# New order of the steps of the layer passes on four engines

### What does this kernel compute?

```python
x = attn_layer(shift_tokens(x), Wqkv[i], q_scale[i], k_scale[i], Wo[i]) + x
x = ffn_layer(shift_tokens(x), ln_g[i], ln_b[i], W1[i], b1[i], W2[i], b2[i]) + x
```

### What does the change do?

All four lists are written anew; no function, wait, bank or buffer changes, and no step is added or taken away. In the cyclic order of a pass:

- TensorE: score 0 and nturn 1 go ahead of rows, out 1 ahead of hid 0. Project 0 goes ahead of down, and score 3 behind down. out 2 goes behind project 2 and out 3 behind project 4. Mix 0 and vo go behind project 6, sums 0 behind project 8, mix 1 ahead of project 9, mix 3 ahead of project 13. sums 2 goes ahead of spread 0, spread 1 behind xturn 0, sums 3 ahead of spread 2, xturn 1 behind it.
- VectorE: keyed 3 goes ahead of rstd, mask 0 and max 0 ahead of gain and newton 1. rotate 0 goes behind mask 2; psum 0 and psum 1 stand ahead of rotate 1. flip 0, mask 3 and max 3 go behind rotate 2, psum 2 behind flip 1, psum 3 ahead of rotate 7, flip 2 behind it.
- ScalarE: new goes ahead of square 0, exp 2 behind square 3, x1 behind square 4, exp 3 behind square 5, z copies 0 to 3 behind square 6. Squares 10 and 11 go ahead of z copy 8, z copies 12 to 14 ahead of nrows, z copy 15 behind center.
- GpSimd: the normalising of the first tiles (pnorm 0 and pnorm 1) goes ahead of scale 2, which now lies behind adds 0 and 1. lower 3 is next, and scale 3 goes ahead of pnorm 2. pnorm 3 stays between adds 5 and 6.

```diff
@@ -71,41 +71,40 @@
 TENSOR_STEPS = [
-    ("spread", 1, 1), ("sums", 2, 1), ("xturn", 0, 1), ("mean", 0, 3), ("xturn", 1, 1), ("spread", 2, 1),
-    ("sums", 3, 1), ("var", 0, 3), ("spread", 3, 1), ("out", 0, 2), ("rows", 0, 3), ("nturn", 1, 1), ("score", 0, 1),
-    ("hid", 0, 3), ("out", 1, 2), ("score", 1, 1), ("hid", 1, 3), ("score", 2, 1), ("hid", 2, 3), ("score", 3, 1),
-    ("down", 0, 3), ("project", 0, 0), ("out", 2, 2), ("project", 1, 0), ("project", 2, 0), ("out", 3, 2),
-    ("project", 3, 0), ("project", 4, 0), ("mix", 0, 1), ("project", 5, 0), ("vo", 0, 2), ("project", 6, 0),
-    ("sums", 0, 0), ("project", 7, 0), ("mix", 1, 1), ("project", 8, 0), ("project", 9, 0), ("sums", 1, 0),
-    ("project", 10, 0), ("nturn", 0, 0), ("project", 11, 0), ("mix", 2, 1), ("project", 12, 0), ("project", 13, 0),
-    ("mix", 3, 1), ("nback", 0, 0), ("spread", 0, 0), ("project", 14, 0), ("project", 15, 0),
+    ("out", 0, 2), ("score", 0, 1), ("nturn", 1, 1), ("rows", 0, 3), ("out", 1, 2), ("hid", 0, 3), ("score", 1, 1),
+    ("hid", 1, 3), ("hid", 2, 3), ("score", 2, 1), ("project", 0, 0), ("down", 0, 3), ("score", 3, 1),
+    ("project", 1, 0), ("project", 2, 0), ("out", 2, 2), ("project", 3, 0), ("project", 4, 0), ("out", 3, 2),
+    ("project", 5, 0), ("project", 6, 0), ("vo", 0, 2), ("mix", 0, 1), ("project", 7, 0), ("project", 8, 0),
+    ("sums", 0, 0), ("mix", 1, 1), ("project", 9, 0), ("sums", 1, 0), ("project", 10, 0), ("nturn", 0, 0),
+    ("project", 11, 0), ("mix", 2, 1), ("project", 12, 0), ("mix", 3, 1), ("project", 13, 0), ("nback", 0, 0),
+    ("sums", 2, 0), ("spread", 0, 0), ("project", 14, 0), ("project", 15, 0), ("xturn", 0, 0), ("spread", 1, 0),
+    ("mean", 0, 2), ("sums", 3, 0), ("spread", 2, 0), ("xturn", 1, 0), ("var", 0, 2), ("spread", 3, 0),
 ]
 VECTOR_STEPS = [
-    ("keyed", 0, 2), ("rotate", 14, 2), ("rotate", 15, 2), ("keyed", 1, 2), ("keyed", 2, 2), ("rstd", 0, 4),
-    ("keyed", 3, 2), ("gain", 0, 4), ("newton", 1, 2), ("mask", 0, 2), ("gated", 0, 4), ("max", 0, 2), ("mask", 1, 2),
-    ("max", 1, 2), ("gated", 1, 4), ("mask", 2, 2), ("gated", 2, 4), ("max", 2, 2), ("psum", 0, 2), ("rotate", 0, 1),
-    ("psum", 1, 2), ("flip", 0, 2), ("rotate", 1, 1), ("mask", 3, 2), ("rotate", 2, 1), ("max", 3, 2), ("psum", 2, 2),
-    ("rotate", 3, 1), ("rotate", 4, 1), ("flip", 1, 2), ("rotate", 5, 1), ("flip", 2, 2), ("rotate", 6, 1),
-    ("rotate", 7, 1), ("psum", 3, 2), ("rotate", 8, 1), ("rotate", 9, 1), ("flip", 3, 2), ("rotate", 10, 1),
-    ("rotate", 11, 1), ("newton", 0, 1), ("rotate", 12, 1), ("rotate", 13, 1),
+    ("rotate", 2, 2), ("flip", 0, 3), ("mask", 3, 3), ("max", 3, 3), ("rotate", 3, 2), ("rotate", 4, 2),
+    ("flip", 1, 3), ("psum", 2, 3), ("rotate", 5, 2), ("rotate", 6, 2), ("psum", 3, 3), ("rotate", 7, 2),
+    ("flip", 2, 3), ("rotate", 8, 2), ("rotate", 9, 2), ("flip", 3, 3), ("rotate", 10, 2), ("rotate", 11, 2),
+    ("newton", 0, 2), ("rotate", 12, 2), ("rotate", 13, 2), ("keyed", 0, 2), ("rotate", 14, 2), ("rotate", 15, 2),
+    ("keyed", 1, 2), ("keyed", 2, 2), ("keyed", 3, 2), ("rstd", 0, 4), ("mask", 0, 2), ("max", 0, 2), ("gain", 0, 4),
+    ("newton", 1, 2), ("gated", 0, 4), ("mask", 1, 2), ("gated", 1, 4), ("max", 1, 2), ("gated", 2, 4),
+    ("mask", 2, 2), ("rotate", 0, 1), ("max", 2, 2), ("psum", 0, 2), ("psum", 1, 2), ("rotate", 1, 1),
 ]
 SCALAR_STEPS = [
-    ("square", 12, 2), ("square", 13, 2), ("zcopy", 12, 3), ("zcopy", 13, 3), ("zcopy", 14, 3), ("square", 14, 2),
-    ("zcopy", 15, 3), ("square", 15, 2), ("center", 0, 4), ("xsq", 0, 4), ("xcopy", 1, 2), ("xcopy", 0, 2),
-    ("nevac", 1, 2), ("bias", 0, 4), ("gelu", 0, 4), ("gelu", 1, 4), ("gelu", 2, 4), ("exp", 0, 2), ("exp", 1, 2),
-    ("square", 0, 1), ("new", 0, 4), ("exp", 2, 2), ("square", 1, 1), ("square", 2, 1), ("x1", 0, 3),
-    ("square", 3, 1), ("square", 4, 1), ("zcopy", 0, 2), ("zcopy", 1, 2), ("vocopy", 0, 3), ("square", 5, 1),
-    ("zcopy", 2, 2), ("zcopy", 3, 2), ("exp", 3, 2), ("square", 6, 1), ("square", 7, 1), ("zcopy", 4, 2),
-    ("zcopy", 5, 2), ("zcopy", 6, 2), ("square", 8, 1), ("nevac", 0, 1), ("square", 9, 1), ("zcopy", 7, 2),
-    ("square", 10, 1), ("zcopy", 8, 2), ("zcopy", 9, 2), ("square", 11, 1), ("zcopy", 10, 2), ("zcopy", 11, 2),
-    ("nrows", 0, 1),
+    ("vocopy", 0, 3), ("square", 6, 1), ("zcopy", 0, 2), ("zcopy", 1, 2), ("zcopy", 2, 2), ("zcopy", 3, 2),
+    ("square", 7, 1), ("zcopy", 4, 2), ("square", 8, 1), ("nevac", 0, 1), ("square", 9, 1), ("zcopy", 5, 2),
+    ("zcopy", 6, 2), ("zcopy", 7, 2), ("square", 10, 1), ("square", 11, 1), ("zcopy", 8, 2), ("zcopy", 9, 2),
+    ("zcopy", 10, 2), ("zcopy", 11, 2), ("zcopy", 12, 2), ("zcopy", 13, 2), ("zcopy", 14, 2), ("nrows", 0, 1),
+    ("square", 12, 1), ("square", 13, 1), ("square", 14, 1), ("square", 15, 1), ("center", 0, 3), ("zcopy", 15, 2),
+    ("xsq", 0, 3), ("xcopy", 1, 1), ("xcopy", 0, 1), ("nevac", 1, 1), ("bias", 0, 3), ("gelu", 0, 3), ("gelu", 1, 3),
+    ("gelu", 2, 3), ("exp", 0, 1), ("exp", 1, 1), ("new", 0, 3), ("square", 0, 0), ("square", 1, 0), ("square", 2, 0),
+    ("square", 3, 0), ("exp", 2, 1), ("square", 4, 0), ("x1", 0, 2), ("square", 5, 0), ("exp", 3, 1),
 ]
 GPSIMD_STEPS = [
-    ("add", 6, 2), ("add", 7, 2), ("add", 8, 2), ("add", 9, 2), ("add", 10, 2), ("add", 11, 2), ("add", 12, 2),
-    ("add", 13, 2), ("add", 14, 2), ("add", 15, 2), ("lower", 0, 2), ("scale", 0, 2), ("lower", 1, 2),
-    ("scale", 1, 2), ("pnorm", 0, 2), ("lower", 2, 2), ("scale", 2, 2), ("add", 0, 1), ("pnorm", 1, 2), ("add", 1, 1),
-    ("lower", 3, 2), ("add", 2, 1), ("pnorm", 2, 2), ("scale", 3, 2), ("add", 3, 1), ("add", 4, 1), ("add", 5, 1),
-    ("pnorm", 3, 2),
+    ("add", 3, 3), ("add", 4, 3), ("add", 5, 3), ("pnorm", 3, 4), ("add", 6, 3), ("add", 7, 3), ("add", 8, 3),
+    ("add", 9, 3), ("add", 10, 3), ("add", 11, 3), ("add", 12, 3), ("add", 13, 3), ("add", 14, 3), ("add", 15, 3),
+    ("lower", 0, 3), ("scale", 0, 3), ("lower", 1, 3), ("scale", 1, 3), ("lower", 2, 3), ("pnorm", 0, 3),
+    ("add", 0, 2), ("pnorm", 1, 3), ("add", 1, 2), ("scale", 2, 3), ("lower", 3, 3), ("add", 2, 2), ("scale", 3, 3),
+    ("pnorm", 2, 3),
 ]
```

### What does the profiler show before the change?

One profiled execution on the slowest core, in us unless ns is written; L12 is line 12 of the kernel. 1 busy time (PEld: TensorE's weight loads), 2 busy tenths in 40 slices (PEclk: granted clock), 3 DMA queues, 4 the chain that ended last, 5 costly groups with the idle time before them and its releaser, 6 DMA issues.

```text
span 2110.2 us, 47076 instructions
## 1 busy us (share of the span) xinstructions
PE 1875.9 (89%) x20040; PEld 812.5 (39%) x20040; DVE 1560.5 (74%) x2524; ACT 913.3 (43%) x1460; POOL 1102.0 (52%) x822
## 2 busy tenths in 40 slices
PE   5999956799999999999999999999999998999974
PEld 2333423344334433444344344333443344344421
DVE  5555557877887788778877877888778878787823
ACT  1344422334454444445444544444444444544531
POOL 2122213765576557655755675567546755675520
PEclk9899987889999999999999999999999999999987
DMA  2200001121311132112212212131113211221100
GB/s 57 81 12 11 1 1 72 69 79 49 115 71 47 53 104 93 64 52 76 94 54 86 81 61 74 59 120 61 49 54 110 86 57 62 80 72 46 57 0 20
DMA packets 91750, 131.42 MB, mean 62 GB/s; under 512 B 16242, under 2 KB 35856, under 8 KB 91536
## 3 DMA queue, kind: packets, MB, share of 16 engines
q1 hardware_dynamic: 91540, 128.41, 17.6%
HBM read 24.54 MB, written 1.05 MB: 12 GB/s over the span
## 4 chain that ended last, share of the span: by engine, by line
PE 67%; DVE 21%; POOL 4%; issue 3%; ACT 2%; DMA 2%; SPq 0%; POOLq 0%; DVEq 0%; ACTq 0%
PE ps_z L1080 15%; PE ps_r L1003 11%; PE ps_s L1056 7%; DVE t L756 6%; PE ps_r L1110 4%; PE ps_z L1072 3%; PE ps_r L1117 3%; PE ps_r L1113 3%; PE ps_z L1013 2%; DVE t L676 2%; POOL k_hat L490 2%; DVE n_tmp L718 2%; PE ps_z L888 2%; DVE rnorm L723 2%; DVE n_tmp L720 2%
## 5 line engine op out<-in xcount | busy, mean ns | idle before, releaser
L756 DVE TENSOR_TENSOR t<-ps_r,rot 128x1024 f32<-128x1024 f32 x384 | 457.8, 1214 | 143.2 <-PE ps_r L1003 136.6
L1003 PE MATMUL ps_r<-xs,w_qk_sb 128*128 128x512 f32 x768 | 436.0, 673 | 41.0 <-ACT sq L556 40.5
L556 ACT ACTIVATE sq<-ps_r 128x512 f32<-128x512 f32 x384 | 229.6, 598 | 353.0 <-DVE t L756 350.7
L490 POOL TENSOR_TENSOR q_hat<-t 128x512 f32<-128x512 f32 x192 | 241.9, 1272 | 210.8 <-DMA t<-t 210.3
L1080 PE MATMUL ps_z<-z,vo 128*128 128x512 f32 x768 | 350.1, 599 | 0.0
L494 POOL TENSOR_TENSOR prob<-prob,top 128x1024 f32<-128x1024 f32 x96 | 182.5, 1901 | 280.2 <-DVE top L785 280.1
L490 POOL TENSOR_TENSOR k_hat<-t 128x512 f32<-128x512 f32 x192 | 242.3, 1276 | 86.4 <-DMA t<-t 86.3
L1003 PEld LDWEIGHTS ps_r<-xs,w_qk_sb 128*128 128x128 f32 x768 | 130.7, 200 | 293.9 <-ACT sq L556 173.4
L504 POOL TENSOR_TENSOR prob<-prob,sinv 128x1024 f32<-128x1024 f32 x96 | 185.9, 1936 | 90.5 <-DVE sinv L790 90.5
L578 ACT ACTIVATE z<-ps_z 128x512 f32<-128x512 f32 x384 | 208.1, 603 | 36.1 <-PE ps_z L1072 35.9
L1080 PEld LDWEIGHTS ps_z<-z,vo 128*128 128x128 f32 x768 | 144.6, 191 | 180.0 <-issue 179.9
(11 more groups left out here) (188 smaller groups left out, 2560.4 us busy)
## 6 DMA issues: line engine op xcount, KB each, us to landing
t<-t SPq DMA_DIRECT2D x768, 128.0 KB, 2.0
rot<-in_dram SPq DMA_DIRECT2D x12, 512.0 KB, 4.8
w_qk_sb<-in_dram SPq DMA_DIRECT2D x24, 256.0 KB, 3.3
w_vt_sb<-in_dram SPq DMA_DIRECT2D x6, 512.0 KB, 4.7
w_o_sb<-in_dram SPq DMA_DIRECT2D x6, 512.0 KB, 5.8
z<-q_hat SPq DMA_DIRECT2D x128, 16.0 KB
w_sb<-in_dram SPq DMA_DIRECT2D x6, 341.0 KB
x_tok<-in_dram SPq DMA_DIRECT2D x4, 256.0 KB, 3.6
```

Source lines behind the costliest of these rows:

```text
L490: nc.gpsimd.tensor_tensor(dst, t12[:, slot, 0, :], t2[:, slot, :], ALU.add).then_inc(added.sem, 1)
L556: nc.scalar.activation(sq[:, n % SQ_SLOTS, :], ps_r[n % 2][:, :], ACT.Square).then_inc(squared.sem, 1)
L756: nc.vector.tensor_tensor(t12[:, slot, :, :], ps_r[n % 2][:, :].unsqueeze(1).to_broadcast([P, 2, SEQ]), rot[:, n // PAIRS, :, :], ALU.mult ...
L1003: nc.tensor.matmul(ps_r[n % 2][:, :], w_qk_sb[:, n, :], xs[:, seq, WIN:WIN + SEQ], start=True, stop=True).then_inc(projected.sem, 1)
```

### What were the times without the change?

| | us |
|---|---|
| median of 3 runs | 2115.53 |
| lowest, highest | 2112.12, 2119.7 |
| span of the profiled execution | 2110.2 |
| TensorE busy | 1875.9 (89%) |
| VectorE busy | 1560.5 (74%) |
| ScalarE busy | 913.3 (43%) |
| GpSimd busy | 1102.0 (52%) |
| all rotates (L756) | 457.8 |
| all projections (L1003) | 436.0 |

### What was expected?

TensorE, busy 94% of the layer passes, was taken as the bound. 15 x 3.3 + 5 x 1.7 = 58 us, less 10 for slips, gave 48: span 2062, median 2067; 8-in-10 range 2032 to 2110.

### What happened to the run time?

Run time went down by 2.7%.

| | before | after |
|---|---|---|
| median of the runs, us | 2115.64 (2112.12 to 2119.7) | 2062.72 (2047.96 to 2079.17) |
| ratio to before, 95% interval | 1 | 0.973, 0.968 to 0.979 |
| span of the profiled execution, us | 2110.2 | 2046.2 |
| mean granted clock | 0.944 | 0.961 |
| TensorE, VectorE busy, us | 1875.9, 1560.5 | 1837.0, 1584.0 |

The changed kernel is 2.7% faster. One of its four runs (2079.17) counts as slow, 1.5% above the fastest: the ratio leaves it out, and the median of the other three is 2053.77. The medians of all four differ by 52.9. The span is 64.0 us shorter, but the profiled execution was the fastest of the four. The runs now spread over 31 us instead of 8. Lines after the lists are one lower than before (L1003 is now L1002).

What follows compares the result with a forecast made beforehand.

Steps and rivals of the forecast that it cites:

- nback to var: TensorE stretch from nback to the next var: 1.6 us a pass shorter, 0.4 from order and 1.2 from clock; 1.2 with vo.
- var to sums1: TensorE stretch from var to the second sums step on ps_s: 0.7 us a pass shorter, 0.5 with vo.
- sums1 to nback: From the second sums step on ps_s to nback, which waits for newton 0: 1.0 us a pass shorter, nothing with vo.
- slips: Allowance for the many thin slacks at TensorE and VectorE: 0.5 us a pass taken back, 10 us over 20 passes.
- The walk: One pass of the new order worked through on four engines, step behind step, with durations from the old profile.
- Newton 0: VectorE step that nback waits for: stays at 6.9 us, as adds 9, 10 and 11 still fall into it.
- The cover of 0.2 for z copies 12 to 14: ScalarE's copies end at 66.7, nback at 66.9; copies later than that delay spread 0 one for one.
- The clock still falls: Rival, chance 0.16: waits at mix 2, mix 3 and nback still lower TensorE's clock; 24 of the 48 us gone, 2091.
- The order does nothing: Rival, chance 0.08: six thin slacks each slip 0.5 us a pass, 50 us back, 2117.
- Slower by half clock: Rival, chance 0.12: TensorE's clock falls already at mix 3, so work up to var runs at half; 30 us slower, 2145.
- More than the walk: Rival, chance 0.04: no slips (10 us) and newton 0 a long step shorter (15 us); 2042 and below.
- Newton 1: VectorE step now beside GpSimd's lower 0: costs up to 1.3 us, hidden by gelu 2 and the table load; put at nothing.

Runs made afterwards that it cites:

- e2: The kernel before, with two added matmuls that nobody reads (512 and 192 columns) ahead of nback's wait: 2094.66 us, ratio 0.991.
- e4: The changed kernel with sums 2 put behind spread 0 again on TensorE: 2075.95 us, ratio 0.982.
- e3: The kernel before, with only sums 2 ahead of spread 0 and z copies 12 to 14 ahead of nrows: 2089.33 us, ratio 0.989.
- e8: e1 with GpSimd's whole list as in the kernel before: 2094.67 us, ratio 0.989.
- e1: The changed kernel with both scale_rot calls moved behind rstd, where GpSimd has just paused: 2044.78 us, ratio 0.968.
- e5: e1 with GpSimd held ahead of add 9 until newton 0 of the same unit is done: 2028.06 us, ratio 0.957.
- e6: e5 with mix 3 back behind project 13 on TensorE: 2025.42 us, ratio 0.955.
- e9: e6 with project 14 moved between nback and sums 2 on TensorE: 2102.22 us, ratio 0.994.
- e10: e9 with rotate 14 ahead of keyed 0 on VectorE: 2089.42 us, ratio 0.986.
- e7: e1 with mix 3 back behind project 13 on TensorE, GpSimd's adds not held: 2056.65 us, ratio 0.968.

### Why was the prediction right?

The forecast was 2067 and the median 2062.72, inside the likeliest case's own range of 2045 to 2085. That the two lie 4 us apart is partly luck. The forecast was a span of 2062 and 5.3 us on top for the median; the profiled span is 2046.2, 16 us less, and the median of all four runs happens to lie 16.5 above it (the 2053.77 without the 2079.17 lies 7.6 above). The terms below miss by 1 to 10 us and in part cancel out. By its steps, for the 20 passes of the table:

| term | predicted | measured |
|---|---|---|
| nback to var | 15 x 1.6 + 5 x 1.2 = 30 | 15 x 1.67 + 5 x 1.21 = 31.1 |
| var to sums1 | 15 x 0.7 + 5 x 0.5 = 13 | 15 x 1.16 - 5 x 0.07 = 17.1 |
| sums1 to nback | 15 x 1.0 = 15 | 15 x 0.42 + 5 x 0.50 = 8.8 |
| slips | -10 | none as such |
| sum | 48 | 57.0 |
| fill and tail, and one pass more | 0 | 7 |

- **nback to var.** Right in size and in cause. The walk gave 8.05, the trace 8.10. e2 to e4 show both parts: the order is worth 0.4 to 0.5 a pass, the clock 0.9 to 1.0 in e3 and e2, and what is left of the 1.67 for the clock in the changed kernel is 1.2 to 1.3. The mean that I started from was a little off: over the 20 passes from var to var it is 9.83 (9.26 with vo), not 9.7.
- **var to sums1.** The walk said 46.8 and I didn't trust it; 12 of the 15 plain passes take 46.54 to 46.60 with no wait, the other three up to 47.2. The 0.5 for slips wasn't needed there. The thin slack at project 8 held because scale 3 now stands ahead of pnorm 2 (e8); I had seen that order as 0.7 at flip 3, and e8 priced it at 1.4 a plain pass and 4.0 with vo. As I had named neither this order nor its worth among the gains, the part of the change on GpSimd was undervalued. Whether the 1.2 gained here is all due to it isn't separated.
- **vo.** I had counted its 3.55 us alike in both kernels, and 0.5 of gain in the passes with it. There is none (51.12 before, 51.19 after), for the new order has a wait in the middle of vo that the old one hadn't:

  ```profile
  1213.01 1.71 PE L979 MATMUL ps_s<-w_o_sb,w_vt_sb 64*128 64x128 f32 x16 [0.95 <-ACT vo L547]
  ```

  It stands in all five passes with vo, here and in e1. The first two vo copies come behind exp 3 on ScalarE, as e8's rows show with a longer wait. A pass with vo so takes 4.3 us more in this stretch than one without (50.86 against 46.56), where vo's own work is 3.55, and in one pass the half clock followed (52.51). Up to 0.95 us in each fourth pass may still be had; no run moved the copies.
- **sums1 to nback.** Predicted 11.6. Plain passes without a collision take 11.0 to 12.5. The three passes with a late scale_rot took the mean to 12.19; e1 gives 11.37. The slip was in a step that the walk didn't hold, not in a thin slack.
- **Newton 0.** I kept 6.9, seen as fixed. It is 4.0 of work and the rest waiting for GpSimd's adds: 4.0 in e5, 6.2 in the pass of e1 shown. The walk had the right end for the wrong reason: in half of the passes (14 of 20 in e1) TensorE itself came to nback last.
- **The cover of 0.2 for z copies 12 to 14** held in the changed kernel, and e6 shows how thin it is: with mix 3 moved by one project, those copies are what TensorE waits for.
- **Rivals.** *The clock still falls*: in one pass only (nback to var 9.26, behind a wait of 1.48). Its premise, that 1.19 kept the clock, was read from too few passes: behind waits of 1.12 to 1.32 the clock of before fell in five passes of nine, and e3 shows that the second stop had a part in it. Its sum was off too: the waits in the walk come to 2.3, not 2.1. *The order does nothing* put 50 us on thin slacks that slip; in the changed kernel they held, and e8 shows that one of them failing costs as much. *Slower by half clock* needed a large wait behind mix 3. e9 and e10 built one by another way, 2.35 us behind nback; the half clock is about 15 us of e9's loss of 77 and 28 of e10's of 64, so the mechanism is real, but it was the smaller part. *More than the walk* was real as well: e1 and e5 show that 2028 needed only two more edits.

**Newton 1**, as it ran beside lower 0 (GpSimd, then VectorE):

```profile
1108.37 1.90 POOL L493 TENSOR_TENSOR prob<-prob,top 128x1024 f32<-128x1024 f32 x1 [7.10 <-DVE top L784]
1109.11 1.21 DVE L711 TENSOR_SCALAR rnorm<-n_x 128x64 int32<-128x64 int32 x1
```

One of its steps took 1.21 instead of 0.20. I had said up to 1.3, hidden by exp 0's table load, and gated 0 and hid 1 came on time. By the Trainium skill's rule (SBUF — State Buffer, Who interferes with whom), as I used it, it could have been 1.9, and 6 us in the sum. The step met a lower that was 0.74 us old, and lost what was left of it. The row is no proof of that rule's case: L711 reads one tile, and the rule that I cited is for instructions with two SBUF inputs.

### What carries over to other kernels?

Walk the new order through all queues, one pass long, and put every instruction that a step issues into the walk, the rare ones too. For each step moved ask three things: what it reads, which bank it writes and who frees it, and what stands ahead of the freer in its own queue; e8 and e9 lost 50 and 77 us, most of it to a square (in e8 the vo copies too) that stood behind steps that it needed nothing from. Before calling a chain of small VectorE steps fixed, look at what GpSimd does beside it: a wait that holds GpSimd back can pay.

### What did the runs show of the hardware?

- A VectorE instruction of 0.7 us (L728) took 5.0 beside four GpSimd instructions that followed each other: it was held by the whole series, not only by the add that it met, and ended 0.55 us behind the last of them. Of the five times that it met the end of the same add in the passes of the changed kernel, it took 0.71 twice, 2.54 twice and 5.0 once. What decides who goes next stays open.
- TensorE's clock answered to how the waiting was cut up. With 1.13 and 0.74 us apart by a project the work behind ran at 2.4 GHz (projects 14 and 15 in 2.26 us), with 2.13 us in one piece partly at 1.2 GHz (3.54), though behind 2.07 in one piece the clock held (e7). With more stops behind it (0.69 and 0.29) a wait of 1.21 was enough (3.68, before). Behind the same wait of 2.35 in e9 some passes kept the clock (1.13 for the project) and others lost it (2.08). What decides between them stays open.
- Work that nobody reads, put into a wait, made the kernel 0.9% faster (e2).
